# Gram sums by single heads instead of pairs of heads, and no selection matmuls

## The chip, the cores and the metric

The kernel runs on one core of a Trainium2 chip. The metric is the device time of one execution in microseconds (us). A run is called with all inputs in HBM and ends with the output in HBM.

## What is computed

The input x is 2 images of 384 channels of 128 x 128 pixels, fp32. Layer 0 normalises it by groups of channels, projects it to 1152 channels (q, k and v) and convolves each channel with its own 3 x 3 filter. Then it is attention between channels: 8 heads of 48 channels each, so that a head's matrix of logits is only 48 x 48, summed over all 16384 pixels:

```
q, k, v = heads(split(dwconv3x3(x_norm @ w_qkv)))      # per head 48 x 16384
q, k    = q / |q|, k / |k|                             # over the pixels
attn    = q @ k.T * temperature                        # 48 x 48 per head and image
out     = sum_i a_i * softmax(top-k_i of attn) @ v     # four values of k
x       = x + w_proj @ out
```

Layer 1 is a second block (projection, an 8 x 8 Fourier filter, a 3 x 3 convolution by channels, a gate and a projection). The change doesn't touch it.

The kernel takes the 48 x 48 sums (the Gram sums) from q and k that are not normalised, and multiplies by the inverse norms afterwards.

## The kernel before, in words

The program has four blocks, one behind the other: statistics of x (to about 166 us of the profile), the **first block** of layer 0 (to about 2184 us), a short **middle** with norms, top-k and softmax and then the product with v (to about 2640 us), and layer 1. The change touches the first block and the middle.

**First block.** It goes over 2 images x 16 chunks of 8 image rows (1024 pixels), 32 chunks in all. Each engine has its order written out by hand, in 18 steps j = 0 to 17 of a chunk. In step j PE projects half of one tile of 128 channels (`project`, line 610, nine matmuls of 512 columns), ACT evicts it to the tile `u` (line 714), and by tables the engines do more in that step:
- ACT starts a tile's convolution with its centre tap (`centre`, line 725, into one of two PSUM accumulators), and DVE adds the other eight taps (`add_tap`, line 898). So DVE waits at a tile's first tap for `centred`. The tiles with q and k are these six; ACT waits with the centre for the tile before the last (`y_ready`).
- PE transposes a finished tile `y` (`turn`, line 633) into PSUM bank 6, four transposes a piece, and ACT copies the piece to `qkT` (line 769), where pixels lie on partitions.
- one tile of v (`LEAD`) has five of its taps done on PE, as diagonal matmuls (`convolve_lead`, line 623, into bank 7), which ACT copies out (line 777). GpSimd adds other taps of v (line 849) from products that ACT makes.
- PE multiplies the Gram sums, a pair of heads at a time (`multiply_gram`, lines 636 to 648), in bank 7 too, behind steps 5, 11, 12 and 17 (`GRAM_AT`). A pair takes 8 matmuls, one for each image row: weights 128 x 96 (q of two heads), moving 128 x 96 (k of two heads), so that out of 96 x 96 the two 48 x 48 blocks on the diagonal are wanted and the rest is not. It waits before for `lead_kept`, as the bank is shared. In the profile an fp32 matmul is two records, so a pair is 16.
- DVE adds the bank to `gram` once a chunk (`add_gram`, line 881, 96 x 384).

**Middle.** The attention wants head 2r on partitions 0 to 47 and head 2r+1 on partitions 64 to 111 (`SLOT` = 64). As the second head's sums lie on partitions 48 to 95, PE moves them with a matmul by a 0/1 matrix `sel` for each image (line 1105), and ACT copies the diagonal blocks to `qk` (line 1164). Behind it PE makes the scales of q (line 1112) and of k (line 1119, once DVE has made `k_diag`, line 1276), and DVE multiplies `qk` by the scales (line 1286) and goes on with logits, top-k and softmax, some 25 us in which PE stands still. PE's waits there are for `t_sel` (GpSimd has made `sel`), `t_norm` and `t_diag`. The next matmul behind them (line 1123) has a contraction of 40 rows only. Then the product with v starts.

Of the kernel before, what the change touches and what calls it, by code (L numbers as in the profile page):

```python
# [31 lines left out]
ALU = mybir.AluOpType  # L32
# [3 lines left out]
P = 128  # L36
# [146 lines left out]
def two_layers(nc, x, wqkv, wdw0, wproj, temperature, a1, a2, a3, a4, filt, win, wdw1, wout,  # L183
# [11 lines left out]
    with ExitStack() as whole:  # L195
# [6 lines left out]
        identity = keep("identity", [P, P])  # L202
        gram = keep("gram", [P, B, PAIRS * 2 * HC])
        squares = keep("squares", [P, B, KT, C])
# [190 lines left out]
        with ExitStack() as ctx:  # L395
# [53 lines left out]
            row_ps, bias_ps = [turned[:, i * W:(i + 1) * W] for i in range(2)], turned[:, 2 * W:2 * W + QT]  # L449
            gram_ps, lead_ps = banks[0:2 * HC, 7, 0:PAIRS * 2 * HC], banks[:, 7, PAIRS * 2 * HC:]  # L450

# [16 lines left out]
            gram_ready = sem("a_gram")  # L468
            gram_added = sem("a_gram_added")
            lead_ready = sem("a_lead")  # L470
# [113 lines left out]
            def _(pe):  # L584
# [29 lines left out]
                def convolve_lead(b, c, r):  # L614
                    g = b * C + c
                    if r == 0:
                        pe.wait_ge(u_written, g * STEPS + 2)

                    after(pe, lead_kept, g * R + r)
                    if r == 0:  # L620
                        after(pe, gram_added, g - 1)
                    for i, tap in enumerate(LEAD_TAPS):
                        last = nc.tensor.matmul(lead_ps, lead_diag[:, i, :], u[:, LEAD, r + tap // 3, tap % 3:tap % 3 + W],  # L623
                                                start=(i == 0), stop=(i == len(LEAD_TAPS) - 1))
                    last.then_inc(lead_ready, 1)
# [10 lines left out]
                def multiply_gram(b, c, p, lead_rows):  # L636
                    g = b * C + c
                    pe.wait_ge(turned_kept, (g * KT + min(2 * p + 2, KT)) * len(PIECES))
                    if p == 0:
                        after(pe, gram_added, g)  # L640

                    pe.wait_ge(lead_kept, lead_rows)
                    left = slice(p * 2 * HC, (p + 1) * 2 * HC)
                    right = slice(CH + p * 2 * HC, CH + (p + 1) * 2 * HC)
                    for r in range(R):
                        last = nc.tensor.matmul(gram_ps[:, left], qkT[:, r, left], qkT[:, r, right],
                                                start=(r == 0), stop=(r == R - 1))
                    last.then_inc(gram_ready, 1)
# [226 lines left out]
            def _(dve):  # L875
                def add_gram(b, c):
                    g = b * C + c
                    dve.wait_ge(gram_ready, (g + 1) * PAIRS)
                    after(dve, gram_added, g)
                    total = gram[0:2 * HC, b, :]  # L880
                    nc.vector.tensor_tensor(total, total, gram_ps, ALU.add).then_inc(gram_added, 1)

                def add_tap(b, c, d, k):
# [9 lines left out]
                    if k == CHAIN - 1:  # L893
# [4 lines left out]
                    nc.vector.scalar_tensor_tensor(image(to), shifted(t, tap), taps[:, t, tap:tap + 1], image(acc[d % 2]),  # L898
                                                   ALU.mult, ALU.add).then_inc(done, 1)

                def scale(i):
# [61 lines left out]
        with ExitStack() as ctx:  # L963
# [24 lines left out]
            qn = sb("qn", [P, PAIRS, B])  # L988
            qk = sb("qk", [P, NB, HC])
            scaled = sb("scaled", [P, NB, HC])  # L990
# [18 lines left out]

            gram_ps = [banks[:, b, 0:PAIRS * 2 * HC] for b in range(B)]  # L1010
            kn_ps = [banks[:, 2 + b, 0:CH] for b in range(B)]
# [7 lines left out]
            t_loaded, t_chain, t_root = sem("t_loaded"), sem("t_chain"), sem("t_root")  # L1019
            t_norm, t_diag, t_gram, t_qk, t_scales = (sem(n) for n in ("t_norm", "t_diag", "t_gram", "t_qk", "t_scales"))  # L1020
            t_exp, t_mixed, t_placed, t_mix = sem("t_exp"), sem("t_mixed"), sem("t_placed"), sem("t_mix")
# [80 lines left out]
            def _(pe):  # L1102
                pe.wait_ge(t_sel, 1 + sum(len(list(pieces(q))) for q in range(len(MEET))))
                for b in range(B):
                    nc.tensor.matmul(gram_ps[b], sel[0:2 * HC, 0, :], gram[0:2 * HC, b, :],
                                     start=True, stop=True).then_inc(t_gram, 1)
                pe.wait_ge(t_norm, 1)
# [49 lines left out]
            def _(act):  # L1157
                act.wait_ge(t_root, 1)
                nc.scalar.activation(nt0[:], ssq[:], ACT.Sqrt).then_inc(t_root, 1)
                for b in range(B):  # L1160
                    act.wait_ge(t_gram, b + 1)
                    for s in range(2):
                        own = slice(s * SLOT, (s + 1) * SLOT)
                        nc.scalar.copy(qk[own, b * PAIRS:(b + 1) * PAIRS, :],
                                       gram_ps[b][own].rearrange("p (r s j) -> p s r j", s=2, j=HC)[:, s]).then_inc(t_qk, 1)
                act.wait_ge(f_weights, 16 * 8)
# [83 lines left out]
            def _(dve):  # L1250
# [30 lines left out]
                for b in range(B):  # L1281
                    dve.wait_ge(t_scales, b + 2)
                    for s in range(2):
                        own, mine = slice(s * SLOT, (s + 1) * SLOT), slice(b * PAIRS, (b + 1) * PAIRS)
                        dve.wait_ge(t_qk, 2 * b + s + 1)
                        nc.vector.tensor_tensor(scaled[own, mine, :], kn_ps[b][own].rearrange(
                            "p (r s j) -> p s r j", s=2, j=HC)[:, s], qk[own, mine, :], ALU.mult).then_inc(t_chain, 1)
                        count[0] += 1
# [564 lines left out]
```

## Time and profile before

| | us |
|---|---|
| median of three runs | 3875.86 |
| the three runs | 3865.54, 3876.83, 3875.86 |
| the profiled execution, its own time | 3866.32 |
| the profiled execution, span | 3864.4 |
| busy in the span: PE, DVE, ACT, POOL | 3481.3, 3294.4, 2853.1, 2901.3 |

"128*96 128x96" in a row is the weights (contraction rows * columns) and the moving operand (partitions x elements) of a matmul. A PE record's length holds its way through the array, so records overlap, and the cost of one is the distance from its start to the next start. PEld is the weight load. PEclk 1.00 is TensorE at 2.4 GHz, 0.5 is 1.2 GHz.

### The profile page before, as it was taken

Reading aid. Unit: us, or ns where it says so; the run is one execution under the profiler, and the core shown is the slowest. Engines: PE = TensorE matmul, PEld = TensorE weight load, DVE = VectorE, ACT = ScalarE, POOL = GpSimd, SP = SyncE. Lnnn points to the kernel's source line nnn. Section 1 sums busy time; section 2 is a strip of 40 time slices with the busy share of each in tenths; the row PEclk is TensorE's granted clock in tenths of the full one; section 3 lists DMA queues with packets and bytes.
Section 4 is the critical chain, followed back from the end, with each engine's and each line's share of the span. In section 5 each row is a group of like instructions: output and inputs, shape, how many; then the busy total and the mean of one; then the engine's idle time right before and its main releaser. Section 6 shows DMA issues by size and latency. Waiting matters only on the chain. (4 is left out here: it accounts for less than half of the span.)

```text
span 3864.4 us, 57623 instructions
## 1 busy us (share of the span) xinstructions
PE 3481.3 (90%) x18564; PEld 2794.5 (72%) x18564; DVE 3294.4 (85%) x3353; ACT 2853.1 (74%) x3967; POOL 2901.3 (75%) x1289
## 2 busy tenths in 40 slices
PE   0599999999999999999999599998999998999997
PEld 0587878878787878878787478887676675766764
DVE  7689999999999999999999856665788887888888
ACT  0289999999998999999999522225777776777774
POOL 1179898888999898898988655555777776777775
PEclk9999999999999999999999699999999999999998
DMA  9611222222123222212121379994232333233232
GB/s 369 258 65 63 73 70 73 71 72 74 61 85 88 74 70 72 79 64 74 63 71 55 132 277 383 379 383 158 97 138 107 146 138 115 98 140 146 106 123 102
DMA packets 207644, 503.66 MB, mean 130 GB/s; under 512 B 13396, under 2 KB 96356, under 8 KB 207076
## 3 DMA queue, kind: packets, MB, share of 16 engines
q1 hardware_dynamic: 183492, 439.13, 31.1%
q10 hardware_dynamic: 16768, 58.83, 3.8%
q0 software_dynamic: 7200, 3.54, 0.5%
q8 instruction: 80, 1.31, 0.1%
q14 instruction: 104, 0.85, 0.1%
HBM read 310.36 MB, written 155.71 MB: 121 GB/s over the span
## 5 line engine op out<-in xcount | busy, mean ns | idle before, releaser
L898 DVE SCALAR_TENSOR_TENSOR banks<-u,taps,banks 128x1024 f32<-128x1024 f32 x1344 | 1681.9, 1286 | 95.1 <-ACT banks L725 75.7
L849 POOL TENSOR_TENSOR pool_y<-pool_y,product 128x1024 f32<-128x1024 f32 x512 | 1224.4, 2391 | 191.8 <-ACT product L725 128.7
L1709 POOL TENSOR_TENSOR p_x<-p_x,f_product 128x1024 f32<-128x1024 f32 (+1 forms) x272 | 616.5, 2266 | 188.1 <-ACT f_product L1621 161.7
L725 ACT ACTIVATE product<-u,taps 128x1024 f32<-128x1024 f32 x640 | 731.2, 1168 | 5.7 <-POOL pool_y L849 5.7
L610 PE MATMUL banks<-x_high,wq_high 128*128 128x512 f32 x1728 | 725.1, 420 | 0.0
L610 PE MATMUL banks<-x_high,wq_low 128*128 128x512 f32 x1728 | 683.6, 396 | 0.0
L610 PE MATMUL banks<-x_low,wq_high 128*128 128x512 f32 x1728 | 682.9, 395 | 0.0
L1762 DVE SCALAR_TENSOR_TENSOR banks<-f_u,taps,banks 128x1024 f32<-128x1024 f32 (+1 forms) x510 | 626.7, 1229 | 8.9 <-ACT banks L1621 1.2
L714 ACT ACTIVATE u<-banks,bias 128x512 f32<-128x512 f32 x576 | 405.3, 704 | 147.9 <-PE banks L610 147.9
L610 PEld LDWEIGHTS banks<-x_low,wq_high 128*128 128x128 f32 x1728 | 325.3, 188 | 79.5
L1241 POOL TENSOR_TENSOR low<-loaded,high 128x1024 fp32r<-128x1024 f32 x96 | 228.8, 2411 | 191.8 <-ACT high L1180 191.8
L610 PEld LDWEIGHTS banks<-x_high,wq_low 128*128 128x128 f32 x1728 | 327.0, 189 | 56.7
L610 PEld LDWEIGHTS banks<-x_high,wq_high 128*128 128x128 f32 x1728 | 326.3, 189 | 57.0
L623 PEld LDWEIGHTS banks<-u,lead_diag 128*128 128x128 f32 x2560 | 318.9, 192 | 66.6 <-ACT lead_y L777 38.1
L623 PE MATMUL banks<-u,lead_diag 128*128 128x128 f32 x2560 | 335.7, 278 | 18.7 <-ACT lead_y L777 16.6
L1697 POOL TENSOR_TENSOR low<-loaded,high 128x1024 fp32r<-128x1024 f32 x93 | 232.1, 2496 | 153.6 <-ACT high L1595 153.6
L1529 PE MATMUL banks<-wi_high,high 128*128 128x384 f32 x768 | 337.1, 439 | 4.6 <-POOL p_x L1692 3.6
L849 POOL TENSOR_TENSOR lead_y<-lead_y,product 128x1024 f32<-128x1024 f32 x128 | 308.1, 2407 | 18.7 <-POOL pool_y L849 2.0
L1751 DVE TENSOR_TENSOR spectra<-banks,filt_sb 128x384 f32<-128x384 f32 x256 | 141.4, 552 | 198.5 <-PE banks L1544 195.0
L1180 ACT CAST high<-loaded 128x1024 fp32r<-128x1024 f32 x96 | 94.4, 1048 | 284.2 <-DVE p_x L1335 198.8
L633 PE MATMUL banks<-identity,y 128*128 128x128 f32 x1536 | 236.7, 277 | 66.0 <-ACT qkT L769 65.1
L1621 ACT ACTIVATE f_product<-f_u,taps 128x1024 f32<-128x1024 f32 (+1 forms) x272 | 296.0, 1106 | 0.1
(212 smaller groups left out, 6910.7 us busy)
## 6 DMA issues: line engine op xcount, KB each, us to landing
st_x<-in_x SPq DMA_DIRECT2D x32, 1536.0 KB, 11.4
loaded<-v_scratch SPq DMA_DIRECT2D x32, 1536.0 KB, 14.1
p_x<-in_x SPq DMA_DIRECT2D x32, 1536.0 KB, 15.9
x_scratch<-p_x ACTq DMA_DIRECT2D x32, 1536.0 KB, 13.1
loaded<-x_scratch SPq DMA_DIRECT2D x32, 1536.0 KB, 9.6
p_x<-x_scratch SPq DMA_DIRECT2D x30, 1536.0 KB, 6.7
out<-p_x SPq DMA_DIRECT2D x30, 1536.0 KB, 5.6
a_x<-in_x SPq DMA_DIRECT2D x29, 1536.0 KB, 7.0
```

The lines of the kernel that those rows point to most:

```text
L610: last = nc.tensor.matmul(up[h], w[:, k, t * P:(t + 1) * P], xp[:, s, k, h * HALF:(h + 1) * HALF], start=(k == 0 and i == 0), stop=(k == T ...
L623: last = nc.tensor.matmul(lead_ps, lead_diag[:, i, :], u[:, LEAD, r + tap // 3, tap % 3:tap % 3 + W], start=(i == 0), stop=(i == len(LEAD_ ...
L633: last = nc.tensor.transpose(turned[:, at_ * P:(at_ + 1) * P], y[:, d % 2, r * W:(r + 1) * W], identity[:])
L714: done = nc.scalar.activation(u[:, t, first:first + n, 1:1 + W], image(up[h][:, 0:n * W]), ACT.Identity, bias=bias[:, b, t:t + 1])
L725: return nc.scalar.activation(image(to), shifted(t, tap), ACT.Copy, scale=taps[:, t, tap:tap + 1])
L849: nc.gpsimd.tensor_tensor(to, to, product[:, ADDED.index((e, i)) % PRODUCTS], ALU.add).then_inc(pooled, 1)
L898: nc.vector.scalar_tensor_tensor(image(to), shifted(t, tap), taps[:, t, tap:tap + 1], image(acc[d % 2]), ALU.mult, ALU.add).then_inc(done, 1)
L1529: last = nc.tensor.matmul(s1_ps[j % 2], xp[:, odd, t, j * P:(j + 1) * P], w[:, t, :], start=(t == 0 and i == 0), stop=(t == T - 1 and i == 2))
L1621: return nc.scalar.activation(rows_of(to, rows), shifted(t, s, tap, rows), ACT.Copy, scale=taps[:, t, tap:tap + 1])
L1697: nc.gpsimd.tensor_tensor(in_blocks(x_low[:, s, t, :]), blocked(loaded[:, s, t, :]), in_blocks(x_high[:, s, t, :]).bitcast(F32), ALU.subtr ...
L1709: nc.gpsimd.tensor_tensor(to, to, product[:, i % PRODUCTS, 0:height(c) * W], ALU.add).then_inc(pooled, 1)
L1762: nc.vector.scalar_tensor_tensor(rows_of(to, rows), shifted(t, s, tap, rows), taps[:, t, tap:tap + 1], rows_of(acc, rows), ALU.mult, ALU.a ...
```

## The change

The sums of a pair of heads become two matmuls of 48 weight columns and 48 moving columns each, the first to partitions 0 to 47 and the second to partitions 64 to 111 of the same PSUM columns. `gram` takes the layout of the attention, 128 x 192 for each image. A memset by DVE clears the bank's part once, as partitions 48 to 63 and 112 to 127 are added but never written. The two selection matmuls, the four copies to `qk` and their semaphores go.

```
-        gram = keep("gram", [P, B, PAIRS * 2 * HC])
+        gram = keep("gram", [P, B * PAIRS, HC])
...
-            gram_ps, lead_ps = banks[0:2 * HC, 7, 0:PAIRS * 2 * HC], banks[:, 7, PAIRS * 2 * HC:]
+            gram_ps, lead_ps = banks[:, 7, 0:PAIRS * HC], banks[:, 7, PAIRS * HC:PAIRS * HC + W]
...
+                    if first_chunk(b, c) and r == 0:
+                        pe.wait_ge(gram_cleared, 1)
...
+                    if p == 0 and first_chunk(b, c):
+                        pe.wait_ge(gram_cleared, 1)
                     pe.wait_ge(lead_kept, lead_rows)
-                    left = slice(p * 2 * HC, (p + 1) * 2 * HC)
-                    right = slice(CH + p * 2 * HC, CH + (p + 1) * 2 * HC)
                     for r in range(R):
-                        last = nc.tensor.matmul(gram_ps[:, left], qkT[:, r, left], qkT[:, r, right],
-                                                start=(r == 0), stop=(r == R - 1))
+                        for s in range(2):
+                            h = 2 * p + s
+                            last = nc.tensor.matmul(gram_ps[s * SLOT:s * SLOT + HC, p * HC:(p + 1) * HC],
+                                                    qkT[:, r, h * HC:(h + 1) * HC], qkT[:, r, CH + h * HC:CH + (h + 1) * HC],
+                                                    start=(r == 0), stop=(r == R - 1))
                     last.then_inc(gram_ready, 1)
...
-                    total = gram[0:2 * HC, b, :]
+                    total = gram[:, b * PAIRS:(b + 1) * PAIRS, :].rearrange("p r j -> p (r j)")
                     nc.vector.tensor_tensor(total, total, gram_ps, ALU.add).then_inc(gram_added, 1)
...
+                nc.vector.memset(gram_ps, 0.0).then_inc(gram_cleared, 1)
...
                 pe.wait_ge(t_sel, 1 + sum(len(list(pieces(q))) for q in range(len(MEET))))
-                for b in range(B):
-                    nc.tensor.matmul(gram_ps[b], sel[0:2 * HC, 0, :], gram[0:2 * HC, b, :],
-                                     start=True, stop=True).then_inc(t_gram, 1)
                 pe.wait_ge(t_norm, 1)
...
-                for b in range(B):
-                    act.wait_ge(t_gram, b + 1)
-                    for s in range(2):
-                        own = slice(s * SLOT, (s + 1) * SLOT)
-                        nc.scalar.copy(qk[own, b * PAIRS:(b + 1) * PAIRS, :],
-                                       gram_ps[b][own].rearrange("p (r s j) -> p s r j", s=2, j=HC)[:, s]).then_inc(t_qk, 1)
...
-                        dve.wait_ge(t_qk, 2 * b + s + 1)
                         nc.vector.tensor_tensor(scaled[own, mine, :], kn_ps[b][own].rearrange(
-                            "p (r s j) -> p s r j", s=2, j=HC)[:, s], qk[own, mine, :], ALU.mult).then_inc(t_chain, 1)
+                            "p (r s j) -> p s r j", s=2, j=HC)[:, s], gram[own, mine, :], ALU.mult).then_inc(t_chain, 1)
```

## Rows read from the trace of the kernel before

**Rows 1.** Stretches of the span, busy us of each engine, granted clock, DMA share and GB/s
```profile
core 0: us, PE busy (x) PEld busy (x) DVE busy (x) ACT busy (x) POOL busy (x), PEclk, DMA share, GB/s
...
600.00:1000.00 400.00, 379.94 (x2284) 317.88 (x2284) 387.61 (x321) 371.37 (x530) 358.81 (x151) 1.00 0.20 70
...
2240.00:2640.00 400.00, 396.45 (x1727) 326.06 (x1726) 249.09 (x302) 98.37 (x100) 224.38 (x99) 0.99 0.96 363
```

**Rows 2.** Groups by line: count, busy us, mean ns, idle before
```profile
L898 DVE SCALAR_TENSOR_TENSOR banks<-u,taps,banks 128x1024 f32<-128x1024 f32 x1344 | 1681.9, 1286 | 95.1 <-ACT banks L725 75.7
...
L646 PE MATMUL banks<-qkT 128*96 128x96 f32 x2048 | 200.4, 251 | 24.4 <-ACT lead_y L777 23.1 <-ACT qkT L769 1.4
...
L881 DVE TENSOR_TENSOR gram<-gram,banks 96x384 f32<-96x384 f32 x32 | 17.4, 544 | 8.0 <-PE banks L646 8.0
```

**Rows 3.** All waits in one chunk, 482.15 to 543.67 us: total, times, longest
```profile
PE banks L633 <- ACT qkT L769: 1.5, 2, 1.2
PE banks L646 <- ACT lead_y L777: 0.8, 1, 0.8
PE banks L623 <- ACT lead_y L777: 0.4, 1, 0.4
...
DVE banks L898 <- ACT banks L725: 1.4, 2, 1.0
...
ACT u L714 <- PE banks L610: 4.0, 8, 1.3
ACT qkT L769 <- PE banks L633: 0.7, 2, 0.6
```

**Rows 4.** Timeline of PE in that chunk: start us, us
```profile
506.56 1.60 PE L646 MATMUL banks<-qkT 128*96 128x96 f32 x16 [0.76 <-ACT lead_y L777]
507.99 0.60 PE L633 MATMUL banks<-identity,y 128*128 128x128 f32 x4
...
510.54 1.28 PE L623 MATMUL banks<-u,lead_diag 128*128 128x128 f32 x10
511.65 0.60 PE L633 MATMUL banks<-identity,y 128*128 128x128 f32 x4
...
527.95 1.55 PE L646 MATMUL banks<-qkT 128*96 128x96 f32 x16
529.33 0.60 PE L633 MATMUL banks<-identity,y 128*128 128x128 f32 x4
...
531.88 1.52 PE L646 MATMUL banks<-qkT 128*96 128x96 f32 x16
533.24 0.60 PE L633 MATMUL banks<-identity,y 128*128 128x128 f32 x4
```

**Rows 5.** Timeline of ACT and DVE in that chunk
```profile
535.97 0.69 ACT L714 ACTIVATE u<-banks,bias 128x512 f32<-128x512 f32 x1 [0.65 <-PE banks L610]
...
526.65 3.67 DVE L898 SCALAR_TENSOR_TENSOR banks<-u,taps,banks 128x1024 f32<-128x1024 f32 x3 [0.38 <-ACT banks L725]
...
537.70 3.67 DVE L898 SCALAR_TENSOR_TENSOR banks<-u,taps,banks 128x1024 f32<-128x1024 f32 x3 [1.01 <-ACT banks L725]
```

**Rows 6.** Timeline behind the first half, all engines
```profile
2187.77 4.03 DVE L1276 TENSOR_SCALAR k_diag<-identity,rn 128x128 f32<-128x128 f32 x6
...
2188.04 2.93 PE L1105 MATMUL banks<-gram,sel 96*128 96x384 f32 x4 [3.94 <-POOL sel L1225]
...
2190.76 2.56 PE L1112 MATMUL banks<-rn,sel 128*128 128x2 f32 x12
...
2193.18 2.91 PE L1119 MATMUL banks<-k_diag,ones 128*128 128x128 f32 x12
...
2194.85 0.74 DVE L1286 TENSOR_TENSOR scaled<-banks,qk 64x192 f32<-64x192 f32 x2 [1.32 <-PE banks L1119]
```

**Rows 7.** Weight loads of the same timeline, at the only narrower contraction
```profile
2193.12 2.68 PEld L1119 LDWEIGHTS banks<-k_diag,ones 128*128 128x128 f32 x12
...
2196.02 0.41 PEld L1123 LDWEIGHTS banks<-p_x 40*128 40x128 f32 x2 [0.22 <-issue]
```

More of the change, by code:

```diff
@@ L468, in two_layers @@
             gram_ready = sem("a_gram")
-            gram_added = sem("a_gram_added")
+            gram_added, gram_cleared = sem("a_gram_added"), sem("a_gram_cleared")
             lead_ready = sem("a_lead")
@@ L988, in two_layers @@
             qn = sb("qn", [P, PAIRS, B])
-            qk = sb("qk", [P, NB, HC])
             scaled = sb("scaled", [P, NB, HC])
@@ L1008, in two_layers @@
             half_filter, spread = spare[0:BINS, T * CH:(T + 1) * CH], spare[0:BINS, (T + 1) * CH:(T + 1) * CH + P]
-            gram_ps = [banks[:, b, 0:PAIRS * 2 * HC] for b in range(B)]
             kn_ps = [banks[:, 2 + b, 0:CH] for b in range(B)]
@@ L1019, in two_layers @@
             t_loaded, t_chain, t_root = sem("t_loaded"), sem("t_chain"), sem("t_root")
-            t_norm, t_diag, t_gram, t_qk, t_scales = (sem(n) for n in ("t_norm", "t_diag", "t_gram", "t_qk", "t_scales"))
+            t_norm, t_diag, t_scales = (sem(n) for n in ("t_norm", "t_diag", "t_scales"))
             t_exp, t_mixed, t_placed, t_mix = sem("t_exp"), sem("t_mixed"), sem("t_placed"), sem("t_mix")
```

## The prediction

> **What bounds the kernel now.** I read the busy shares by stretch first, for where the span lies [rows 1]. The part that the change touches 32 times over is the first block, and in its steady part (600 to 1000 us) DVE is busy for 387.6 of 400 us, PE for 379.9 and ACT for 371.4, with DMA at 0.20 and the granted clock at 1.00, that is 2.4 GHz. So no transfer bounds it, and DVE, PE and ACT lie within 4% of each other; shares alone cannot say which of them sets the pace. In the product with v (2240 to 2640 us) DMA is busy for 0.96 of the time; the change adds nothing there or behind.
>
> The waits of one chunk say more [rows 3]. The chunk lasts from 482.15 to 543.67 us, 61.5 us. DVE waits for 1.4 us in it, always for ACT's centre tap, at 526.65 and 537.70 [rows 5]. ACT waits for 4.7 us, only for PE. PE waits for 2.7 us, only for ACT. Nobody waits for DVE. So DVE, the busiest, is a follower; the loop that paces the chunk goes from PE to ACT and back. It has two legs. On one, ACT is late and PE waits for it: the last such wait ends at 506.56, at the Gram sums of step 5 [rows 4]. From there PE runs without a wait, ACT follows and waits ten times, the last at 535.97 [rows 5], and 1.7 us later its centre tap lets DVE go on at 537.70. Then ACT has no wait until the next chunk's 508.7 or so. The leg on which PE sets the pace therefore holds three of the chunk's four Gram groups (steps 5, 11, 12). The fourth, at step 17, has most of PE's 2.7 us of waits behind it, and half a microsecond more in it is hidden.
>
> **Part 1, the Gram matmuls.** A group of 16 records takes from its start to the next operation's start 1.43, 1.38 and 1.36 us [rows 4], 4.17 us for the three; the 2048 records [rows 2] are 128 groups. At 1.36 us a record costs 85 ns. The same view has a group with 128 weight columns and 128 moving ones: 10 records in 1.11 us, 111 ns each. Between 96 and 128 columns that is 26 ns for 32, or 0.81 ns a column. Carried down to 48 columns, a record costs 85 - 48 x 0.81 = 46 ns. The change makes 32 records out of 16, so a group costs 32 x 46 = 1.47 us if the two heads go one behind the other: 3 x 1.47 - 4.17 = +0.24 us a chunk. No row has fewer than 96 weight columns, so this price has bounds: below, half of it (23 ns a record, both halves of the array at once); above, 85 ns, where the cost is by record and not by column, 2.72 us a group.
>
> **Part 2, changing the array's shape.** Before, every matmul of this block uses the array whole. Now a group uses it by halves, with whole-array operations ahead of it (512 moving columns) and behind it (transposes). One place in the trace has such a change: the matmul of 40 contraction rows behind the scales of k [rows 7]. The weight loads ahead of it come every (2.68 - 0.33) / 11 = 0.21 us, the last at 2195.47; the next would be due at 2195.68 and comes at 2196.02, 0.34 us late, with "issue" as its cause. This was at 1.2 GHz (the loads of 128 columns take 0.33 us). The same spacing in the first block is 0.11 us, so at 2.4 GHz I put the lateness at 0.34 x 0.11 / 0.21 = 0.18 us at most. A part of that is that 128 columns are no longer loaded under the matmul ahead; the way in loads only 48, and on the way out the load of 128 sets the pace already. I take 0.11 us a change of shape, 0.22 us a group, with 0 and 0.36 us as its ends: 3 x 0.22 = +0.66 us a chunk. The Trainium skill (TensorEngine Tiling (Array Packing), Key Properties) says that changing the tiling mode drains TensorE; this row agrees, in another shape than ours. Without that rule and row the sum would be 0.66 us a chunk lower.
>
> **The first block together.** (0.24 + 0.66) x 31 periods = +28 us. DVE's slack of 1.4 us a chunk does not cover it, since DVE waits behind this leg and is not waited for. In the tail two groups run one behind the other at the low clock, ahead of the last add: +0.4 us.
>
> **Part 3, what gets cheaper.** `add_gram` goes from 384 to 192 elements, 0.54 us [rows 2] to about 0.37 us (the multiplies of 192 elements, two in 0.74 us [rows 6]). In the loop DVE only follows, so it yields nothing but once, at the end: -0.2 us. In the middle the selection matmuls start at 2188.04 and the next matmul at 2190.76, 2.7 us [rows 6]. Without them the q scales start at 2188.04 and are through by 2190.5. But the k scales need `k_diag`, which DVE ends at 2191.80; they start at 2193.18 now, so they come 1.3 us earlier, not 2.7, and all that follows to the product with v with them. ACT's copies lie beside this. What is late next is `k_diag`. -1.3 us.
>
> **Part 4, the small additions.** The memset of DVE is ahead of the weights' scaling, at the block's start: between 0 and the 0.54 us of a whole add; GpSimd's memset of `gram`, beside it, is halved. I take 0. The two waits for the memset are passed some 15 us later, and what is queued behind them on PE meets no delay.
>
> **Sum.** 28 + 0.4 - 0.2 - 1.3 = +27 us. The profiled execution took 3866.3 us, 2 us over its span, so it would take 3893; it lies 9.5 us under the median of 3875.9, and against the median it is 3903 us.
>
> **Rivals.**
> - *The two heads overlap.* They stand on different halves of the array, and the group then costs down to 0.74 us + 0.22 = 0.96: 3 x 0.96 - 4.17 = -1.29 us a chunk, -40 us, and with part 3 -42: 3834 us. DVE caps it: 1.4 us of waits and 0.17 us of the shorter add are all that a chunk can lose, 31 x 1.57 = 49 us, so 3825 is the floor, also where changes of shape are free. For it: one head's weights can load while the other's matmul runs. Against it: in a stream of records with equal weights and moving columns the cost is 85 ns at 96 and 111 ns at 128 [rows 4], which a single queue of weight loads would set alone, and overlapping the matmuls would not shorten that queue. It turns faster where a group costs under 4.17 / 3 = 1.39 us. The same page (Key Properties) says that different tiles can execute weight loads and matmuls in parallel, which is this rival; no row here shows it.
> - *One behind the other, and the change of shape is free.* Part 1 alone: +7 us, less 1.5: 3882 us, within what can be told. For it: the way from 512-column to 96-column records shows no loss now.
> - *A record has a floor.* If 48-column records can't follow each other faster than, say, 65 ns, half way from 46 to 85, a group is 2.08 + 0.22 us, +2.73 us a chunk, +85 us, with part 3 +84: 3960. The decisive point is the same leg. Nothing in the trace is short enough to show it. The Trainium skill (TensorE: Matmul & The Clock Gate, Back-to-back issue gap) gives 62 ns a matmul as one such floor; by it a group would be, as an estimate, 32 x 62 = 1.98 us.
> - *Nothing changes*, because the loop is held by ACT alone. The ten waits of ACT speak against it.
>
> **The numbers.** A difference under 0.3% (12 us) cannot be told from none here. Chances: forecast 0.34, overlap 0.32, free change of shape 0.20, floor 0.11, rest 0.03. By sign: faster 0.32; within 0.3% 0.23 (the free change, and the low end of the forecast: 1.47 + 0.05 us a group); slower 0.45. Range: down to 3832, which takes in the overlap with paid changes of shape and leaves out its free form, and up to 3945, which takes in 85 ns no more than a floor near 60 ns. The forecast's own range is 3882 to 3916 (changes of shape from 0 to 0.36 us a group).
>
> **What would show it.** Right: `multiply_gram` has 4096 records; its group lasts about 1.7 us from start to next start; the chunk goes from 61.5 to about 62.4 us; DVE's waits for ACT grow from 1.4 to some 2.5 us a chunk; the middle is 1.3 us shorter between `k_diag` and the logits. Wrong: a group under 1.39 us and DVE waits near zero (overlap); a chunk that is longer with PE waiting more, not less; or a period that stays at 61.5 although the groups change, which would mean that I have the loop wrong.

## The result, and the profile after

| | before | after |
|---|---|---|
| median of six runs, us | 3869.29 | 3853.24 |
| lowest to highest | 3865.54 to 3876.83 | 3849.20 to 3856.97 |
| the profiled execution, its own time | 3866.32 | 3856.97 |
| its span | 3864.4 | 3855.1 |

The ratio is 0.9955, with a 95% interval from 0.9941 to 0.9969: the kernel became 0.45% faster, where I had forecast 0.7% slower. Lines below line 610 have moved: `project` is L611, `convolve_lead` L626, `turn` L636, `multiply_gram` L651, ACT's copies L775 (`qkT`) and L783 (lead), its evictions L720 and centre taps L731, `add_gram` L887, the taps L904.

PE's timeline first, steps 11 and 12 of the chunk that [rows 4] shows before:

```profile
526.08 0.40 PE L611 MATMUL banks<-x_low,wq_high 128*128 128x512 f32 x1
526.40 0.92 PE L651 MATMUL banks<-qkT 128*48 128x48 f32 x32
527.26 0.66 PE L636 MATMUL banks<-identity,y 128*128 128x128 f32 x4
527.67 0.48 PE L611 MATMUL banks<-x_high,wq_high 128*128 128x512 f32 x1
...
529.62 0.39 PE L611 MATMUL banks<-x_low,wq_high 128*128 128x512 f32 x1
529.94 0.92 PE L651 MATMUL banks<-qkT 128*48 128x48 f32 x32
```

A group takes 0.86 us to the next start, where it took 1.36 to 1.43: 32 records, 27 ns each on the average (run 3 below shows what this average is made of). The change of the array's shape is seen beside it. From the last 512-column matmul to the group it is 0.32 us, and before it was 0.23 (the spacing of these matmuls), so 0.09 us; on the way out, from `turn` to the next `project`, it is 0.41 against 0.36 us, so 0.05 us. From group to group it is 3.54 us, and was 3.93 [rows 4].

All waits of the chunk from 481.04 to 541.29 us (total, times, longest), to be held against [rows 3]:

```profile
ACT u L720 <- PE banks L611: 3.5, 8, 1.3
...
PE banks L636 <- ACT qkT L775: 1.9, 2, 1.6
...
PE banks L651 <- ACT lead_y L783: 0.8, 1, 0.8
...
DVE banks L904 <- ACT banks L731: 0.3, 1, 0.3
```

DVE's wait has shrunk from 1.4 to 0.3 us, ACT's from 4.0 to 3.5, and PE's has grown a little (1.5 to 1.9 us for `qkT`). That is the forecast's loop in the other direction: a shorter leg of PE, and DVE close to being the bound. The chunk lasts 60.3 us against 61.5.

But not every chunk does. The distances between DVE's adds, of which there is one a chunk, in us, first image and then second:

```
before  61.5 61.5 61.5 61.5 61.5 61.5 61.5 61.5 61.5 61.5 61.7 61.7 61.7 61.9 | 66.8
        61.7 61.5 61.5 61.5 61.5 61.5 61.5 61.5 61.5 61.5 61.5 61.7 61.7 61.7 60.9 34.9
after   60.3 60.3 64.2 60.2 63.6 60.3 64.2 60.3 63.5 60.3 60.4 60.4 60.4 60.5 | 66.0
        60.8 60.3 60.3 64.0 60.2 63.2 60.3 64.0 60.3 64.1 60.3 60.4 60.4 60.4 59.7 33.5
```

Eight chunks of after are 2.9 to 3.9 us too long, 28 us together. The first add comes at 296.27 us (297.64 before) and the last at 2173.10 (2184.14): the 31 periods lost 9.7 us, although the 23 that are not too long lost 0.8 to 1.4 us each, most of them 1.2. PE's timeline in the third of them shows the place:

```profile
418.82 0.93 PE L651 MATMUL banks<-qkT 128*48 128x48 f32 x32
419.68 0.66 PE L636 MATMUL banks<-identity,y 128*128 128x128 f32 x4
424.61 0.79 PE L611 MATMUL banks<-x_high,wq_high 128*128 128x512 f32 x1 [4.28 <-issue]
425.20 0.63 PE L611 MATMUL banks<-x_high,wq_low 128*128 128x512 f32 x1
425.62 0.63 PE L611 MATMUL banks<-x_low,wq_high 128*128 128x512 f32 x1
```

PE stands still for 4.28 us with "issue" as the cause: it waited for no other engine and no transfer of data. In the sum over the whole span this is the one row of PE's waits that [rows 3] has nothing like (total, times, longest):

```profile
PE banks L611 <- issue: 32.7, 8, 4.4
```

Eight times, as there are eight long chunks. The clock falls with it. The windows around one stall (PE, PEld, DVE, ACT and POOL busy, granted clock, DMA share, GB/s):

```profile
413.00:419.00 6.00, 5.67 (x34) 4.11 (x33) 5.96 (x7) 6.00 (x10) 5.71 (x3) 1.00 0.00 1
420.40:424.60 4.20, 0.00 (x0) 0.00 (x0) 4.20 (x5) 4.20 (x6) 4.06 (x2) 0.73 0.29 105
424.60:429.00 4.40, 4.39 (x11) 3.42 (x12) 4.33 (x4) 0.55 (x3) 4.11 (x3) 0.50 0.19 60
```

The granted clock fell while PE did nothing, and for the 4.4 us behind it was 0.50, that is 1.2 GHz, so PE's next nine matmuls come every 0.43 us and not every 0.23. And the page's table of DMA queues (packets, MB, share) has one line that the change altered. Before:

```profile
q8 instruction: 80, 1.31, 0.1%
```

And after:

```profile
q8 instruction: 160, 2.62, 0.3%
```

This queue carries code, in pieces of 16 KB (2.62 MB / 160). The new kernel fetches twice as many. PE's first block goes over chunks 2 to 11 of an image in a hardware loop whose body is two chunks: five passes, four jumps back in each image, eight in all. The stalls stand at the jumps: PE's branch instruction is at 419.5 us in the trace, and the queue's pieces come at 419.8 and 420.5 us and then seven more up to the next jump, nine in that pass. In the trace of before, no piece comes between 413.3 and 930.1 us, a stretch that holds all four jumps of the first image.

The middle, all engines, beside [rows 6]. Before, it began with this row:

```profile
2185.57 0.74 POOL L1220 MEMSET sel<- 128x768 f32 x1 [3.19 <-POOLq L395]
```

And after:

```profile
2176.17 0.74 POOL L1218 MEMSET sel<- 128x768 f32 x1 [3.19 <-POOLq L396]
...
2178.34 4.08 DVE L1274 TENSOR_SCALAR k_diag<-identity,rn 128x128 f32<-128x128 f32 x6
...
2178.67 2.72 PE L1116 MATMUL banks<-rn,sel 128*128 128x2 f32 x12 [5.61 <-POOL sel L1223]
...
2182.57 2.69 PE L1123 MATMUL banks<-k_diag,ones 128*128 128x128 f32 x11 [1.19 <-DVE k_diag L1274]
...
2184.23 0.74 DVE L1283 TENSOR_TENSOR scaled<-banks,gram 64x192 f32<-64x192 f32 x2 [1.73 <-PE banks L1123]
```

The scales of q start where the selection stood, PE waits for `k_diag`, and from the memset of `sel` to the first `scaled` it is 8.06 us. Before it was 9.28 us, from 2185.57 to 2194.85.

### The profile page after: what moved, and what is told of

It reads as the page before. It is cut to its first block and busy times, and to the rows that moved or that the text cites. A ratio compares the mean times of both kernels' runs of the same rounds, so it can differ in the third digit from the quotient of the medians.

```text
span 3855.1 us, 61708 instructions
## 1 busy us (share of the span) xinstructions
PE 3439.1 (89%) x20608; PEld 2729.5 (71%) x20608; DVE 3289.7 (85%) x3354; ACT 2851.5 (74%) x3963; POOL 2901.0 (75%) x1289
## 3 DMA queue, kind: packets, MB, share of 16 engines
q0 software_dynamic: 7200, 3.54, 0.5%
q8 instruction: 160, 2.62, 0.3%
## 5 line engine op out<-in xcount | busy, mean ns | idle before, releaser
L904 DVE SCALAR_TENSOR_TENSOR banks<-u,taps,banks 128x1024 f32<-128x1024 f32 x1344 | 1684.1, 1286 | 90.0 <-ACT banks L731 69.9
L611 PE MATMUL banks<-x_high,wq_high 128*128 128x512 f32 x1728 | 731.5, 423 | 32.7 <-issue 32.7
L731 ACT ACTIVATE product<-u,taps 128x1024 f32<-128x1024 f32 x640 | 729.4, 1165 | 8.1 <-POOL pool_y L855 8.1
L611 PE MATMUL banks<-x_high,wq_low 128*128 128x512 f32 x1728 | 688.8, 399 | 0.0
L611 PE MATMUL banks<-x_low,wq_high 128*128 128x512 f32 x1728 | 687.7, 398 | 0.0
L720 ACT ACTIVATE u<-banks,bias 128x512 f32<-128x512 f32 x576 | 403.9, 701 | 158.9 <-PE banks L611 158.7
L611 PEld LDWEIGHTS banks<-x_high,wq_high 128*128 128x128 f32 x1728 | 329.6, 191 | 92.0 <-issue 34.6
L611 PEld LDWEIGHTS banks<-x_low,wq_high 128*128 128x128 f32 x1728 | 328.7, 190 | 80.7
L611 PEld LDWEIGHTS banks<-x_high,wq_low 128*128 128x128 f32 x1728 | 330.5, 191 | 57.3
L626 PEld LDWEIGHTS banks<-u,lead_diag 128*128 128x128 f32 x2560 | 320.4, 192 | 59.8 <-ACT lead_y L783 33.5
L626 PE MATMUL banks<-u,lead_diag 128*128 128x128 f32 x2560 | 334.4, 278 | 16.7 <-ACT lead_y L783 15.4
L636 PE MATMUL banks<-identity,y 128*128 128x128 f32 x1536 | 245.7, 284 | 66.7 <-ACT qkT L775 66.5
```

The source lines that it names most:

```text
L611: last = nc.tensor.matmul(up[h], w[:, k, t * P:(t + 1) * P], xp[:, s, k, h * HALF:(h + 1) * HALF], start=(k == 0 and i == 0), stop=(k == T ...
L636: last = nc.tensor.transpose(turned[:, at_ * P:(at_ + 1) * P], y[:, d % 2, r * W:(r + 1) * W], identity[:])
L720: done = nc.scalar.activation(u[:, t, first:first + n, 1:1 + W], image(up[h][:, 0:n * W]), ACT.Identity, bias=bias[:, b, t:t + 1])
L731: return nc.scalar.activation(image(to), shifted(t, tap), ACT.Copy, scale=taps[:, t, tap:tap + 1])
```

## The experiments

Two theories were on trial at first. **A**: the heads overlap on two halves of the array, which would be worth some 39 us, and the jumps back of PE's loop give 28 of them back, because the longer code of PE is no longer held. **B**: the overlap is worth 10 us or so, and the long chunks have another cause, such as the clock or a transfer that collides. A run for which one number is given was executed once. "Straight" below means that PE's first block is written out, without the loop; nothing is computed otherwise.

**1. The new kernel without the loop** (four executions).

```
-                over_images(pe, chunk)
+                [chunk(b, c, c % 2) for b in range(B) for c in range(C)]
```

> The new kernel, with PE's loop over pairs of chunks in the first block written out straight (the same matmuls and waits in the same order, no jump back). Theory fetch: the eight waits of PE on issue in the new kernel (about 4 us each, one at each jump back of that loop, 32.7 us in all) come from the loop body having outgrown what PE holds of its instructions; without a jump back they go, every chunk lasts 60.3 us, and the kernel is 25 to 30 us shorter than the new one, 3822 to 3830 us. Rival: the waits come from something else (a DMA ahead of the instructions, the half-array matmuls themselves); then straight code shows them as well and the time stays at 3853 us within 0.3%. Rival: straight code must be fetched all the time and is slower everywhere; chunks over 60.3 us.

Measured: 3833.71 us (3828.49 to 3839.57) against 3868.09, ratio 0.9913, interval 0.9898 to 0.9928. The 4.3 us waits for "issue" are gone, and all chunks of the loop take 60.3 or 60.4 us. Theory A.

**2. The kernel before with the same edit** (eleven executions).

> The kernel before, with the same loop of PE written out straight: the control. Theory fetch: the kernel before has no waits on issue in PE's matmuls of that block, so straight code changes nothing, within 0.3% of 3869 us, chunks of 61.5 us. Rival (straight code is better or worse in itself): a difference here, which has to be taken off that of the new kernel written out.

Measured: 3871.48 us, ratio 1.0008 (0.9999 to 1.0017). So leaving the loop brings nothing by itself: before, its jumps were free, with chunks of 61.5 us in the loop and 61.6 straight. The gain of run 1 is the new code's alone. The queue of code has 125 pieces here and 80 in the loop's form: eight passes that are fetched anew cost 45 pieces more, 5.6 a pass as it is written out.

**3. Both heads on one half** (straight).

```
-                            last = nc.tensor.matmul(gram_ps[s * SLOT:s * SLOT + HC, p * HC:(p + 1) * HC],
+                            last = nc.tensor.matmul(gram_ps[0:HC, p * HC:(p + 1) * HC],
...
-                                                    start=(r == 0), stop=(r == R - 1))
+                                                    start=(r == 0 and s == 0), stop=(r == R - 1 and s == 1))
```

> The new kernel written out straight, but both heads of a pair go to the same half of the array (partitions 0 to 47) and are summed into one 48 x 48 block: same records, same order. It leaves out the second head's own sums. Theory overlap: the 27 ns a record of the new kernel come from the two halves working at once; on one half a record costs 46 ns or what its columns ask, a group about 1.5 us or more, chunks of 61.5 us or longer. Rival: 27 ns is what a record of 48 columns costs anywhere; then a group stays at 0.86 us.

The same records in the same order, only that the second head goes to partitions 0 to 47 too. PE's timeline:

```profile
533.00 1.64 PE L651 MATMUL banks<-qkT 128*48 128x48 f32 x32
534.57 0.66 PE L636 MATMUL banks<-identity,y 128*128 128x128 f32 x4
```

1.57 us a group, 49 ns a record on the average, a chunk of 62.5 us and 3892.51 us in all. The starts of single records in the traces say more than the averages. Here they come every 45 ns, one at a time. In run 1 they come two at a time, 5 to 7 ns apart, and the next two 45 ns behind the first: a record takes 45 ns of its half in both kernels, and in the new one the two halves work at once, which makes 22.5 ns a record. What the averages hold beyond that is the group's ends. The first step is 36 ns longer than the others (81 against 45), and from the last record to `turn` it is 139 ns, in run 1 as here.

So it is the second head's place, not the smaller matmul, that halves the price. The edit moves the second head to the first one's partitions and to its PSUM columns too; a run with both heads on one half and in different columns was not made, so the half of the array and the PSUM addresses are not told apart.

**4. One head behind the other** (straight): both halves, but all eight rows of one head before those of the next.

```
-                    for r in range(R):
-                        for s in range(2):
+                    for s in range(2):
+                        for r in range(R):
```

> The new kernel written out straight, with the loops over heads and rows swapped: eight matmuls of the first head on the left half, then eight of the second on the right half. Theory overlap by neighbours: only records next to each other on different halves overlap, so now 15 of 16 matmuls stand behind one on their own half, and the group costs near what one half gives (about 1.5 us). Rival: PE looks further ahead than the neighbour, or the price is by record; then it stays near 0.86 us.

```profile
529.61 1.50 PE L651 MATMUL banks<-qkT 128*48 128x48 f32 x32
531.04 0.66 PE L636 MATMUL banks<-identity,y 128*128 128x128 f32 x4
```

1.43 us a group; chunk 62.0 us; 3877.33 us. Both halves are used, and nearly nothing is saved. The records come one at a time, every 45 ns, but for three that start with a record of the other half, where the second head begins; these are the 0.14 us by which the group is shorter than in run 3. So only records that stand close together in the stream overlap. Runs 1, 3 and 4 also give the slope of the loop. The chunk grows from 60.4 to 62.0 and 62.5 us where three groups grow by 3 x 0.57 = 1.7 and 3 x 0.71 = 2.1 us.

**5 and 6. The loop kept, its body made shorter.** The second head is multiplied only in the first two pairs (run 5) or the first three (run 6).

```
-                        for s in range(2):
+                        for s in range(2 if p < 2 else 1):
```

> The new kernel with its loops as they are; pairs 2 and 3 multiply only their first head (it leaves out the sums of two of eight heads), so that PE's loop body holds 64 matmul records (and as many weight loads) less than the new kernel's and 64 more than that of the kernel before. Theory fetch: there is one size beyond which each jump back costs about 4 us, somewhere between the two bodies; here either all eight jumps cost it or none does. Rival: the loss grows with each record added, and is about half here, some 2 us a jump.

> As the run with two pairs, but only pair 3 multiplies its first head alone (one of eight heads left out): 32 matmul records less in PE's loop body than the new kernel's. Theory fetch: all eight jumps back cost about 4 us or none does; together with the run with two pairs this narrows the size. Rival: the loss is in proportion, 3 us a jump.

With runs 5 and 6 the sums of some heads are left out. Run 5 took 3841.70 us, with odd loop chunks of 61.0 to 62.8 us among the 60.2; run 6, whose body is the longer one, took 3828.06 us without a stall, all loop chunks at 60.3 or close. PE's waits in run 5:

```profile
PE banks L611 <- issue: 10.0, 3, 3.4
PE banks L636 <- issue: 2.5, 5, 0.7
```

The queue of code has 156 pieces in run 5 and 86 in run 6. I had thought that length decides. It does not: the shorter body stalls and the longer one does not. Theory A in that form fell, and so did its rival, a loss in proportion to the records: run 5 alone would fit it (its adds span 1864.1 us against 1848.0 in run 6, 2.0 us a jump), but run 6 should then lose more and loses nothing. The new form, **A2**: what counts is where the body lies. A body between six and seven pieces long touches seven pieces of 16 KB or eight, by where it begins.

**9 and 10. The loop kept whole, its place moved** (run 9 four executions, run 10 one). One-column matmuls into a bank that is cleared later, put far ahead, in the statistics block; each has two records and two weight loads, so 56 of them move the loop by 224 instructions and 25 by 100.

```
                pe.wait_ge(consts_loaded, 16 * 8)
+               for _ in range(225 // 4):
+                   nc.tensor.matmul(banks[:, 7, 0:1], group_avg[:], identity[:, 0:1], start=True, stop=True)
```

> The new kernel with its loops, unchanged but for 56 one-column matmuls into an unused bank in the statistics block, where PE is idle: they move all code of PE behind them by 224 instructions, and are in the time of nothing else. The run with three pairs has a larger loop body than the one with two and yet no waits, so size alone does not decide. Theory place: the instruction transfers of queue 8 carry 16 KB each, and a loop is kept or fetched anew at each jump back depending on how many such pieces its body touches; by the counts of transfers a body of the new kernel is about 6.8 pieces long and touches 7 or 8 of them by where it begins, and a shift of 224 instructions (about 0.9 of a piece) brings it to 7. Then the eight waits go, chunks last 60.3 us, queue 8 has some 90 transfers where it has 160, and the time is that of the straight kernel, 3828 to 3838 us. Rival: the body is too large in itself; the shift changes nothing, 3853 us.

> The same with 25 such matmuls, a shift of 100 instructions (0.4 of a piece). Theory place: the body still touches eight pieces, queue 8 keeps about 160 transfers and the waits at the jumps stay in number, though they may be shorter, as the place where PE runs out of instructions moves. Rival: any matmul put there, or any shift, removes the waits.

Run 9 has more work than the new kernel and is 25 us faster: 3828.24 us (3825.57 to 3830.84) against 3867.48, ratio 0.9899, interval 0.9882 to 0.9915. Its jump at the same place of the timeline:

```profile
418.82 0.92 PE L653 MATMUL banks<-qkT 128*48 128x48 f32 x32
419.68 0.66 PE L638 MATMUL banks<-identity,y 128*128 128x128 f32 x4
420.09 0.48 PE L613 MATMUL banks<-x_high,wq_high 128*128 128x512 f32 x1
```

`turn` starts at the very time that it starts in the new kernel, and the next matmul comes 0.41 us later instead of 4.93. Run 10 keeps stalls: 3843.73 us, with jump chunks of 61.2 to 63.3 us. The page's line of the queue of code, run 9:

```profile
q8 instruction: 89, 1.46, 0.2%
```

And run 10:

```profile
q8 instruction: 161, 2.64, 0.3%
```

Straight, the new kernel fetches 141 pieces (run 1); in run 9 the eight repeated passes save 141 - 89 = 52 of them, and its trace has no piece at all between 404.2 and 907.9 us, over all four jumps of the first image. In the kernel of the change there are 160, more than straight: at each jump (160 - 89) / 8 = 8.9 pieces are fetched again, the whole body and some ahead of need. That the body's place decides is shown.

Where the line runs can be worked out from the traces. Run 1 has 4090 instructions of PE more than run 2 and 16 pieces more, so a piece is 256 instructions. From one jump back to the next PE executes 1777 in the change, 6.94 pieces (the passes written out are shorter, as the loop's arithmetic on registers goes). It is 5.94 pieces before the change, 6.44 in run 5 and 6.69 in run 6. Counted from the program's start in pieces:

```
                body begins at   its length   stalls
before               7.15           5.94        no
run 5                7.59           6.44        yes
run 6                7.72           6.69        no
the change           7.85           6.94        yes
run 10               8.25           6.94        yes
run 9                8.71           6.94        no
```

What PE holds ahead of the first instruction counted isn't in the traces. But if the pieces' borders are put 0.29 to 0.34 of a piece off this count, the three bodies that stall touch eight pieces and the three others touch seven, and no other place of the borders does that. So all six fit A2 with one number fitted. It remains a fit: no run moved the body step by step. It also says that a body of 6.94 pieces is free only where it begins within some 15 instructions of a border, so run 9's shift of 224 met a narrow place.

**7. Two of the four groups nearly out** (straight), to see whether DVE is the floor that the forecast put under the chunk.

```
-                    for r in range(R):
+                    for r in range(R if p < 2 else 1):
...
-                                                    start=(r == 0), stop=(r == R - 1))
+                                                    start=(r == 0), stop=(r == (R - 1 if p < 2 else 0)))
```

> The new kernel written out straight, with pairs 2 and 3 cut to one image row of eight (it leaves out seven rows of their sums): PE's two groups of steps 11 and 12 nearly go. Theory DVE floor: in the straight kernel DVE waits only 0.3 us of 60.4 a chunk, so shorter Gram groups bring at most that: 60.0 to 60.2 us a chunk, though PE's leg is 1.5 us shorter. Rival: PE and ACT pace it still; then 58.9 us.

Measured: chunk 59.7 us, 3810.39 us in all, and between 600 and 1000 us no wait of DVE at all, while PE waits in those 400 us for ACT:

```profile
PE banks L636 <- ACT qkT L775: 11.9, 12, 1.6
PE banks L651 <- ACT lead_y L783: 6.0, 7, 0.9
```

PE's leg is out and DVE is the bound. The floor is real, but it lies 0.2 us lower than the forecast put it (61.5 - 1.57 = 59.9 us) and 0.3 us under what I expected of this run; why was not followed up.

**8. More work for DVE in the kernel before** (loops kept): a second read of the Gram bank ahead of the add, 0.48 us a chunk from start to start.

```
+            spare_stats = sb("spare_stats", [P, 6])
...
+                    nc.vector.bn_stats(spare_stats[0:2 * HC], gram_ps)
                     nc.vector.tensor_tensor(total, total, gram_ps, ALU.add).then_inc(gram_added, 1)
```

> The kernel before, with one more DVE instruction of about 0.5 us a chunk ahead of the Gram add (its result is not used). Theory: DVE follows there and has 1.4 us of waits, so the chunk stays at 61.5 us and DVE's waits shrink by about 0.5 us. Rival: DVE paces the loop, and the chunk grows to 62.0 us.

```profile
607.01 0.55 DVE L882 BATCH_NORM_STATS2 spare_stats<-banks 96x6 f32<-96x384 f32 x1
607.49 0.53 DVE L883 TENSOR_TENSOR gram<-gram,banks 96x384 f32<-96x384 f32 x1
```

The chunk stays at 61.5 us, and the whole takes 3868.94 us, 4.6 less than the run of the kernel before beside it. DVE's waits between 600 and 1000 us, in this run:

```profile
DVE banks L900 <- ACT banks L726: 7.2, 7, 1.1
```

And in the kernel before:

```profile
DVE banks L898 <- ACT banks L725: 9.5, 13, 1.1
```

Of the 3.1 us that were added in this stretch (6.5 chunks), 2.3 came out of DVE's waits for ACT, and the chunk did not grow. So before the change DVE is a follower, as [rows 3] says.

**11. The selection matmuls back** (straight), ahead of the wait for the norms, their results unused: four matmuls of 192 moving columns in place of the two of 384.

> The new kernel written out straight, with matmuls by the selection matrix put back ahead of the q scales (their result is not used; the copies by ACT stay out). Theory: they take 2.7 us on PE, but k_diag hides half of it; from the start of GpSimd's memset of sel to the first multiply by the scales it is 9.3 us instead of 8.1, so the middle is 1.2 us longer. Rival: PE does not matter there, 8.1 us.

```profile
2149.36 0.74 POOL L1223 MEMSET sel<- 128x768 f32 x1 [3.18 <-POOLq L396]
...
2154.55 2.56 PE L1121 MATMUL banks<-rn,sel 128*128 128x2 f32 x12
...
2158.64 0.35 DVE L1288 TENSOR_TENSOR scaled<-banks,gram 64x192 f32<-64x192 f32 x1 [1.32 <-PE banks L1128]
```

From `sel` to `scaled` it is 9.28 us, and 8.04 in run 1 (2149.26 to 2157.30): 1.24 us for 2.7 us of PE's work, because `k_diag` covers the rest. In the whole time, 3829.66 us, it can't be told.

**12. The first pair twice** (straight), which lengthens one group alone, the one of step 17.

```
-                    for r in range(R):
+                    for r in [*range(R), *range(R)] if p == 0 else range(R):
```

> The new kernel written out straight, with pair 0 (step 17) multiplied twice over (rows 0 to 7, then again from a fresh start, so the sums are the same): its group takes 1.7 us instead of 0.86. Theory of the leg: at step 17 ACT sets the pace and PE waits some 2 us behind it, so the chunk stays at 60.4 us (within 0.1). Rival: PE sets the pace everywhere, and the chunk grows by 0.86 us to 61.2.

```profile
548.11 1.65 PE L651 MATMUL banks<-qkT 128*48 128x48 f32 x64
549.68 0.66 PE L636 MATMUL banks<-identity,y 128*128 128x128 f32 x4
```

The group takes 1.57 us instead of 0.85, and the chunk stays at 60.3 us. PE's waits for `qkT` between 600 and 1000 us fall from 13.8 us in run 1 to 9.1: the group grew into them. The whole took 3838.69 us; its first add comes at 304.66 us against 295.73 in run 1, so nearly all of what is longer lies ahead of the first chunk's end. TensorE was slow for longer there. Its 512-column matmuls come every 0.43 us up to 191.9 us in this run, and every 0.23 us from 177.7 on in run 1. The trace's first record of a granted clock of 1.00 is at 192.6 us here and at 174.7 in run 1. Ahead of it the view shows 1.00 too, for want of a record, but the spacing of 0.43 us is the one that the stall above shows at 0.50. The window from 176 to 193 us (PE, PEld, DVE, ACT and POOL busy, granted clock, DMA share, GB/s), in this run:

```profile
176.00:193.00 17.00, 17.00 (x60) 14.79 (x59) 0.92 (x2) 3.12 (x7) 0.00 (x0) 1.00 0.00 1
```

And in run 1, with nearly twice PE's records in the same time:

```profile
176.00:193.00 17.00, 17.00 (x115) 15.41 (x115) 0.00 (x0) 6.30 (x15) 2.19 (x1) 1.00 0.00 1
```

So the edit is not what made the whole longer, and 3838.69 us lies within the four executions of run 1 (3828.49 to 3839.57).

## Why the prediction was wrong, step by step

- **What bounds the first block: held.** Three of the four groups count in full (runs 3 and 4: +1.6 and +2.1 us a chunk for 1.7 and 2.1 us in three groups), the fourth is hidden (run 12), and DVE follows (run 8). With the groups that were measured the leg gives 3 x (3.54 - 3.93) = -1.17 us a chunk, and the trace has -1.2.
- **Part 1, the step that failed.** I priced a record at 46 ns, and on its half it takes 45 ns in all runs. What failed is the choice that the two heads go one behind the other. Their matmuls alternate, on different columns, and two records run at once: 32 records are 16 x 45 ns = 0.72 us, 0.86 us with the group's ends, and not 1.47. This is the lower bound of the price, half of 46 ns. I had it as a rival, at 0.32, and argued against it that a single queue of weight loads would set the pace; from 96 and 128 columns, where each record used the array's whole width, that could not be read. The Trainium skill (TensorEngine Tiling (Array Packing), Key Properties) says that different tiles can execute weight loads and matmuls in parallel; the traces agree, with two records started within 7 ns on different halves, and 45 ns apart on one. The rival of a floor fell too: records follow each other every 22.5 ns on the average inside a group. The Trainium skill (TensorE: Matmul & The Clock Gate, Back-to-back issue gap) gives about 25 ns as the floor between matmuls, and 62 ns only with hardware decode off, a condition that the prediction left out; of the two, the traces agree with the first and not with 62 ns.
- **Part 2, near, a little too cheap.** The two changes of shape were put at 0.22 us a group. Around the group they cost 0.09 us in and 0.05 us out, and inside it the first and the last step hold another 0.14 us (0.86 - 0.72), 0.28 us in all, within the forecast's ends of 0 and 0.36. That it came so near owes something to luck, as it was scaled from one row at the low clock and in another shape.
- **The sum of the block.** With 0.86 + 0.14 = 1.00 us a group it would be 3 x 1.00 - 4.17 = -1.17 us, times 31 = -36 us; run 9 has -38.9 us over its 31 periods. The 2.6 us between them are not accounted for.
- **What the forecast did not see.** The change issues 2048 more records on PE, and as many weight loads. I priced them as time on the array alone and never as code. The eight stalls at the loop's jumps give back 28 us (run 9 against the change: 38.9 - 9.7 = 29.2 us). Runs 1, 9 and 2 show this. The queue of code was on the page of before, with 80 pieces and none at the jumps. The Trainium skill (Runtime: NRT & Kernel Launch, Instruction fetch mechanics) says that code comes in blocks of 16 KiB, that PE's instruction memory is 128 KiB, and that a taken branch to a target outside the current window of two blocks stalls until that is fetched. The traces agree on the blocks, 16 KB a piece, and on the stall, up to 4.4 us. They do not agree on the window: in run 9 the jump goes back by 6.94 pieces and nothing is fetched, and the measurement decides. Of the size alone, 6.94 pieces against the 8 that 128 KiB make, the body would have fitted in either place.
- **Tail: off the path.** The +0.4 us and the -0.2 us do not show in the end. The block ends not with the last add but with the last store of v: it is issued at 2173.07 us, and the next block's first operation starts 3.1 us later, at 2176.17, just as it started 3.1 us behind that store before (2182.47 and 2185.57). Of the 11.0 us by which the last add comes earlier, 9.4 arrive there.
- **Part 3, the middle: held.** -1.3 us forecast, -1.22 us in the trace, and 1.24 by run 11, with `k_diag` next in line as foretold.
- **Part 4: held.** The first add comes no later than before (296.27 us against 297.64).
- **The numbers.** The overlap rival said 3834 us from a median of 3875.9, that is -42 us. The change without its stalls gives -39 us (run 9). The result, 3853 us, is 50 us under the forecast and in the low half of the range. It lies between that rival and no change, and came out of a gain that I held less likely, and a loss that none of my cases had, so that it falls into the range at all is luck.

The best version of these is the change with PE's loop out of the stall: 0.9899 with the loop moved (run 9), 0.9913 with it written out (run 1), and their intervals overlap. The first depends on every instruction that stands ahead of it on PE, so the second is the one to keep.

## What to carry to other kernels

Small matmuls on different halves of TensorE's columns overlap only if they stand close together in the stream, so write the loop over the halves innermost. Read their price from the starts of single records, as a group's mean mixes it with the cost of its ends. When a change adds instructions inside a hardware loop, read the page's queue of code as well: its count times the piece's size, against a run without the loop, tells whether the body is fetched again at its jumps, and an "issue" wait once a pass is the sign that it is not. A gain that shows in the typical period and not in the whole calls for the list of all periods, not for their mean.

## What the runs showed of the hardware

- Records of an fp32 matmul of 48 weight and 48 moving columns, at 2.4 GHz: every 45 ns if all go to partitions 0 to 47 of the output (run 3); if the matmuls alternate between partitions 0 to 47 and 64 to 111, two start 5 to 7 ns apart and the next two 45 ns behind the first (run 1). With 16 records of one half ahead of 16 of the other, only three overlap (run 4).
- Going from whole-array matmuls to halves and back cost 0.28 us a group at 2.4 GHz: 0.09 us ahead of it, 0.05 us behind it, 0.14 us in its first and last step.
- A loop of PE whose body is 6.94 pieces of 16 KB ran without any fetch at its jumps in one place (run 9), and 224 instructions earlier in the code it stalled for up to 4.4 us at each; there 8.9 pieces are fetched a jump.
- In the 4.4 us behind a stall of 4.2 us the granted clock was 0.50, so a stall costs more than its own length in PE's work: nine matmuls at 0.43 us instead of 0.23 are another 1.8 us. The chunk grew by 2.9 to 3.9 us, less than both together, as PE then waits less for ACT: between 298 and 1000 us, with four stalls, 29.3 us in the change and 37.1 us in run 9.
